# Two layers of linear-memory attention on one core: units of the attention loaded ahead, and the gate's input buffers

## The chip, the cores and the metric

The kernel runs on one core of a Trainium2 chip. The metric is the time of one execution on the device in microseconds (us). The core has a matrix engine (TensorE, PE in the profile), VectorE (DVE), ScalarE (ACT), GpSimd (POOL) and SyncE (SP), which issues most transfers between the device's memory and the core's SBUF; GpSimd issues some too. Engines run their own instruction streams and meet at semaphores.

## The reference

The whole is a model of two layers on 8 batches of 512 tokens with 256 features. Layer 0 makes two causal attentions of 16 heads (one on low-rank projections with rotary terms, "ATTN"; one on scaled and mixed columns, "FFN"), and multiplies them as a gate onto the tokens:

```python
kv_d = x @ w_kv_d; q_d = x @ w_q_d                      # ATTN, on the normalised tokens
k = concat(kv_d @ w_k_u, rope(x @ w_rope_k)); q = concat(q_d @ w_q_u, rope(q_d @ w_rope_q))
out = softmax(mask(q k^T / 4)) @ (kv_d @ w_v_u) @ w_o
...
y = softmax(mask(Qf Kf^T / 4)) @ V @ Wp                 # FFN, on the same tokens
```

In the kernel the gate is `x1 = x + s * y * sigmoid(y)`, with `s` the ATTN output and `y` the FFN output. Layer 1 runs a recurrent memory over 8 segments of 64 tokens for 16 heads (its input is the normalised `x1`), and beside it a spline layer that picks for each token one of 64 tiles by the signs of its features (`sign(x) @ sign(mean(slopes))`), takes minimum and maximum over all tokens of a tile, and looks up a spline.

## The kernel before

The program has five stages, one block after another; a block ends when every engine is through, waits for transfers among them.

1. `load_layer0` (about 20 us): weights.
2. `project_layer0`: a loop over the 8 batches `b`. TensorE projects, ScalarE and GpSimd split each of four tensors (q and k of ATTN, q and k of FFN) into three bf16 parts (`split_hi`, `take_hi`, `split_mid`, `take_mid`), SyncE stores 24 pieces of them (L339) and two of the values (L342) to the device's memory. ScalarE may write a part again only once its last store has landed (L425 of `split_hi` waits for `stored`). VectorE normalises the next batch (`moments`, `scale`) and multiplies the rotary terms (`rope`), one batch ahead of TensorE.
3. `attend_layer0`: 64 units `u` (4 heads of one batch, ATTN and FFN in turn). A unit needs seven loads (`Units.load`, L146, L149, L152) into one of `NSLOT` = 8 slots: three of q, three of k, one of the values. TensorE runs two units ahead with the scores (L746), VectorE takes row maxima (L852), TensorE computes turned scores (L768), ScalarE exponentials. For its maxima each slot's k tile needs 12 rows of ones and zeros (partitions 96 to 107), which are written once for all (L523); loads write partitions 0 to 95.
4. `gate_layer0`: a loop over batches. SyncE loads for batch `b` the attention's outputs `oT` and the inverse sums (`load(b)`, 8 transfers L944 and L945, 256 KB each), GpSimd multiplies them (`scale`, L1018), TensorE projects (L1065), VectorE gates (L1210, L1213), GpSimd adds `x` (L1045) and takes powers for the normalisation (L1023, L1025), VectorE normalises (L1239). Two stages behind come signs, scores (L1103), the choice of the tile (L1263 and on) and its look-up. The signs of the slopes are summed, made signs, stored to memory and loaded again as columns (L981, L984); `make_member` (L1250 to L1253) multiplies them into the score matrix. The order of GpSimd is written by hand: `x1(b)`, first power of batch `b - 1`, `scale(b + 2, FFN)`, second power, `scale(b + 2, ATTN)`.
5. `recur_layer1`: the recurrence.

The early loads are in a table in `project_layer0`; in the stage's SyncE loop, after the stores of batch `b`, units `EARLY[b]` are loaded:

```python
EARLY = {3: (0, 1), 4: (2, 3), 5: (4, 5), 6: (6, 7)}
```

Of the kernel before, what the change touches and what calls it, by code (L numbers as in the profile page):

```python
# [125 lines left out]
class Units:  # L126


    NSLOT, N_LOAD = 8, 7

# [145 lines left out]
def project_layer0(nc, ps, seen, w, cst, col, A, units, parts_dram, v_dram):  # L276
# [3 lines left out]
    with ExitStack() as ctx:  # L280
# [29 lines left out]
        EARLY = {3: (0, 1), 4: (2, 3), 5: (4, 5), 6: (6, 7)}  # L310
# [166 lines left out]
        def _(dve):  # L477
# [20 lines left out]

            def rope(turn, p, n):
                at = 4 * n  # L500
                dve.wait_ge(rope_psum, upto(turn, p, 2, n + 1))
                if not (early(turn) and p == 0):

                    dve.wait_ge(rope_full, upto(turn, p, 2, n - 1))
                nc.vector.tensor_tensor(rc[n][:, :], ps[:, at + 1, :], cst[:, slice(*col["rope_c"])], ALU.mult)
                done = nc.vector.tensor_tensor(rs[n][:, :], ps[:, at + 2, :], cst[:, slice(*col["rope_s"])], ALU.mult)
                done.then_inc(rope_terms, 1)

            def batch(turn, p, last):
                if not last:  # L510
                    moments(turn, p + 1)
                rope(turn, p, 0)
                if not last:

                    dve.wait_ge(xt_psum, upto(turn, p, 1, 1))
                    scale(turn, p + 1)
                rope(turn, p, 1)

            by_pairs(dve, normalise, batch)
            nc.vector.memset(units.behind[:, 0:S - P], 0.0)  # L520
            nc.vector.tensor_copy(units.behind[:, S - P:S], cst[:, slice(*col["mask_qk"])])
            for n in range(units.NSLOT):
                last = nc.vector.tensor_copy(  # L523
                    units.ks[n][STACK:STACK + MROWS, :, :],
                    cst[STACK:STACK + MROWS, slice(*col["own_max"])].unsqueeze(2).broadcast_to([MROWS, GH, S]))
            last.then_inc(behind_set, 1)
            dve.wait_ge(behind_set, 1)
# [86 lines left out]
def attend_layer0(nc, ps, w, cst, col, A, units, o_dram, inv_dram, wqk_dram, wv_dram):  # L614
# [18 lines left out]
    with ExitStack() as ctx:  # L633
# [30 lines left out]
        def _(sp):  # L664
# [12 lines left out]

            for u in range(NU):
# [195 lines left out]
def gate_layer0(nc, ps, w, cst, col, cst_cols2, A, o_dram, inv_dram, want_dram, x1_dram, xt_dram, xn_dram, pack_dram, ends_row):  # L874
# [4 lines left out]
    N_LOAD = 2 * KC  # L879
    NT = NBLK * NTILE  # L880
    with ExitStack() as ctx:
        t = Scope(nc, ctx, cleared=True)
        x, x1 = ([t.sb(f"g_{n}{p}", [P, NBLK, HID]) for p in range(PAR)] for n in ("x", "x1"))
        oT, sums = ([[t.sb(f"g_{n}{p}{kind}", [P, KC, S]) for kind in range(2)] for p in range(PAR)] for n in ("oT", "sum"))
# [25 lines left out]
        loaded = [[t.sem(f"g_loaded{p}{kind}") for kind in range(2)] for p in range(PAR)]  # L910
# [24 lines left out]
        def _(sp):  # L935
# [3 lines left out]
            def load(b):  # L939
                q = b % PAR  # L940
# [35 lines left out]
            load(1)  # L976
            sp.wait_ge(inverted, 1)
# [7 lines left out]
            def load_next(b):  # L985
                sp.wait_ge(y_projected, b + 1)
                sp.wait_ge(s_projected, b + 1)
                if b + PAR == B - 1:
                    sp.wait_ge(inverse_out, 32)
                load(b + PAR)  # L990

            load_next(0)
            for b in range(B + 2):
                if b < B:
# [6 lines left out]
                if b + 1 + PAR < B:  # L1001
                    load_next(b + 1)
# [9 lines left out]
        def _(pool):  # L1012
# [3 lines left out]
            def scale(b, kind):  # L1016
                pool.wait_ge(loaded[b % PAR][kind], 16 * N_LOAD * (b // PAR + 1))
                nc.gpsimd.tensor_tensor(oT[b % PAR][kind][:, :, :], oT[b % PAR][kind][:, :, :],  # L1018
                                        sums[b % PAR][kind][:, :, :], ALU.mult).then_inc(scaled, 1)
# [37 lines left out]
        def _(pe):  # L1057
            ident = cst[:, slice(*col["ident"])]

            def project(b, kind, projected):  # L1060
                wo = w["o_a"] if kind == ATTN else w["o_f"]
                bank = 2 if kind == ATTN else 0
                for k in range(NBLK):
                    for c in range(KC):
                        last = nc.tensor.matmul(ps[:, bank + k // 2, (k % 2) * HID:(k % 2 + 1) * HID],  # L1065
                                                oT[b % PAR][kind][:, c, k * P:(k + 1) * P], wo[:, c, :], start=(c == 0), stop=(c == KC - 1))
# [126 lines left out]
        def _(dve):  # L1193
# [108 lines left out]
            for b in range(B + 2):  # L1302
                if b == 1:
                    make_member()
# [881 lines left out]
```

## Time and profile before

| | |
|---|---|
| median of three runs | 2823.19 us (2815.02 to 2824.31) |
| the profiled execution, whole | 2823.49 us |
| its span, first to last instruction | 2821.5 us |
| PE / DVE / ACT / POOL busy | 2512.3 / 1964.1 / 1586.9 / 745.5 us |
| projection, from the first store to the end of its block | 59.1 to 297.8 us |
| attention | 297.8 to 972 us |
| gate | 972 to 1190.7 us |
| recurrence | 1190.7 to 2821.5 us |

An engine's busy time is no bound by itself, since the stages have different limits: a stage has to be read in a window of its own. A timeline row gives the start, the time covered, the engine, line and tiles, and in square brackets how long the engine was idle before and who released it. `SPq` is SyncE's queue; its rows are the issuing of transfers, not their duration. PEclk is the granted clock of TensorE, as a share of the full one.

### The profile page before, as it was taken

The numbers are of one execution on the slowest core, as the hardware profiler recorded it, in microseconds if no ns is written. First come the engines' busy times: TensorE is split into PE (matmuls) and PEld (weight loads), VectorE is DVE, ScalarE is ACT, GpSimd is POOL, SyncE is SP. The second block draws the span as 40 slices with busy tenths as digits, with TensorE's granted clock in tenths as the row PEclk, the third lists the DMA queues.
The fourth block names the chain that finished last, engine by engine and source line by source line (L and its number), as shares of the span: only waits on it lengthen the run. The fifth ranks groups of instructions, "written<-read, shape, count | busy, mean of one in ns | idle before, by whom it ended". The sixth has DMA issues, their size and how long they took to land.

```text
span 2821.5 us, 50075 instructions
## 1 busy us (share of the span) xinstructions
PE 2512.3 (89%) x17700; PEld 1886.5 (67%) x17700; DVE 1964.1 (70%) x6385; ACT 1586.9 (56%) x2877; POOL 745.5 (26%) x875
## 2 busy tenths in 40 slices
PE   4886699999999667499999999999999999999998
PEld 2442233333333255378888889999999999999997
DVE  3424677777777349778898887777676777767675
ACT  2553477777777423255655665555555555555553
POOL 3776265521111245111111111111111111111111
PEclk9887799999999878599999999999999999999999
DMA  2576355633333166321112211011101002010100
GB/s 82 170 196 185 105 187 185 186 116 110 107 104 89 50 208 250 124 110 61 43 52 75 87 44 48 21 40 55 53 23 40 24 23 86 22 41 23 40 12 10
DMA packets 142933, 246.03 MB, mean 87 GB/s; under 512 B 29792, under 2 KB 102624, under 8 KB 137568
## 3 DMA queue, kind: packets, MB, share of 16 engines
q1 hardware_dynamic: 128736, 215.02, 24.0%
q0 software_dynamic: 13952, 27.82, 3.1%
q8 instruction: 144, 2.36, 0.4%
q14 instruction: 101, 0.83, 0.1%
HBM read 158.13 MB, written 84.62 MB: 86 GB/s over the span
## 4 chain that ended last, share of the span: by engine, by line
PE 47%; DVE 7%; ACT 2%; issue 2%; DMA 0%; POOL 0%; SPq 0%; DVEq 0%; POOLq 0%
PE ps L1591 11%; PE ps L1684 7%; PE ps L1667 6%; PE ps L1655 6%; PE ps L1577 6%; PE ps L1644 4%; PE ps L1626 2%; PE ps L1613 2%; PE ps L1674 2%; PE ps L1635 2%; DVE m_delta L1919 1%; DVE m_mem L1928 1%; ACT m_eq L1767 0%; DVE m_sk L1874 0%; DVE m_rowmax L1883 0%
## 5 line engine op out<-in xcount | busy, mean ns | idle before, releaser
L852 DVE CUSTOM_DVE_ANT_0 a_masked<-ps,a_behind 128x128 bf16<-128x128 f32 (+3 forms) x1024 | 446.4, 487 | 143.7 <-PE ps L746 142.0
L1591 PE MATMUL ps<-m_xT,m_wqk 128*128 128x512 f32 x1536 | 422.4, 411 | 11.7 <-DVE m_own L2093 10.4
L834 ACT ACTIVATE a_p<-ps 128x1024 f32<-128x1024 f32 (+2 forms) x384 | 337.9, 881 | 163.5 <-PE ps L771 161.9
L1543 POOL TENSOR_TENSOR m_pr<-m_near,m_prec 128x512 f32<-128x512 f32 x128 | 133.5, 1043 | 807.0 <-DVE m_prec L1893 807.0
L1795 ACT ACTIVATE m_am<-ps,m_rd 64x128 f32<-64x128 f32 x896 | 262.6, 356 | 91.5 <-DVE m_rd L1914 88.9
L1591 PEld LDWEIGHTS ps<-m_xT,m_wqk 128*128 128x128 f32 x1536 | 271.7, 190 | 59.0 <-DVE m_own L2093 10.7
L746 PE MATMUL ps<-a_k,a_q 96*128 96x128 bf16 (+3 forms) x1024 | 234.7, 311 | 83.7 <-DVE a_rowmax L852 51.7
L1667 PEld LDWEIGHTS ps<-m_delta,m_kn 128*128 128x128 f32 x1792 | 236.4, 191 | 40.9 <-DVE m_delta L1919 12.7
L1667 PE MATMUL ps<-m_delta,m_kn 128*128 128x129 f32 x1792 | 241.9, 277 | 16.7 <-ACT m_am L1795 12.8
L1928 DVE TENSOR_TENSOR m_mem<-m_mem,ps 128x258 f32<-128x258 f32 x448 | 184.2, 423 | 97.2 <-PE ps L1667 91.2
L1655 PE MATMUL ps<-m_mem,m_sg 128*128 128x129 f32 x1792 | 239.9, 276 | 12.7 <-DVE m_mem L1928 12.5
L746 PEld LDWEIGHTS ps<-a_k,a_q 96*128 96x128 bf16 x1024 | 67.3, 98 | 274.0 <-DVE a_rowmax L852 221.5
L1684 PE MATMUL ps<-m_wo,m_at 128*128 128x256 f32 x1024 | 244.0, 392 | 2.1 <-DVE m_at L1936 2.1
L1919 DVE SCALAR_TENSOR_TENSOR m_delta<-ps,m_rd,m_v 64x128 f32<-64x128 f32 x768 | 236.2, 347 | 13.5
L693 POOL DMA_DIRECT2D outs<-a_o x256 | 128.5, 509 | 427.2 <-ACT a_o L821 415.3
L1684 PEld LDWEIGHTS ps<-m_wo,m_at 128*128 128x128 f32 x1024 | 231.9, 306 | 2.3 <-issue 2.3
L1655 PEld LDWEIGHTS ps<-m_mem,m_sg 128*128 128x128 f32 x1792 | 218.2, 191 | 17.7 <-DVE m_mem L1928 17.2
L768 PE MATMUL ps<-a_q,a_k 108*128 108x512 bf16 (+3 forms) x1024 | 228.8, 303 | 1.0 <-ACT a_p L834 1.0
L1539 POOL COPY m_sg<-m_sk 128x512 f32<-128x512 f32 x128 | 81.5, 637 | 541.8 <-DVE m_sk L1874 541.8
L1787 ACT ACTIVATE m_at<-ps,m_share 128x512 f32<-128x512 f32 x128 | 88.0, 687 | 228.8 <-PE ps L1644 228.8
L1577 PE MATMUL ps<-m_wv,m_xT 128*128 128x512 f32 x768 | 194.8, 402 | 0.0
L786 PE MATMUL ps<-a_p,a_v 128*17 128x512 f32 (+3 forms) x2048 | 192.0, 448 | 2.4 <-ACT a_o L821 2.4
(247 smaller groups left out, 4576.3 us busy)
## 6 DMA issues: line engine op xcount, KB each, us to landing
m_xT<-xt_dram SPq DMA_DIRECT2D x32, 1024.0 KB, 5.1
parts<-p_part SPq DMA_DIRECT2D x192, 128.0 KB, 2.8
a_q<-parts SPq DMA_DIRECT2D x64, 192.0 KB
a_k<-parts SPq DMA_DIRECT2D x64, 192.0 KB
values<-p_v SPq DMA_DIRECT2D x16, 544.0 KB
a_v<-values SPq DMA_DIRECT2D x64, 136.0 KB
outs<-a_o POOLq DMA_DIRECT2D x256, 34.0 KB, 2.2
a_q<-parts SPq DMA_DIRECT2D x64, 128.0 KB
```

What stands on the lines that cost most here:

```text
L746: last = nc.tensor.matmul(ps[:, bank, h * wide:(h + 1) * wide], qs[slot][0:STACK, h0 + h, k * P:(k + 1) * P], ks[slot][0:STACK, h0 + h, 0: ...
L768: nc.tensor.matmul(ps[:, bank, h * wide:(h + 1) * wide], ks[slot][0:STACK + MROWS, h0 + lo + h, k * P:(k + 1) * P], qs[slot][0:STACK + MRO ...
L834: nc.scalar.activation(pt[u % 2][:, h0:h0 + n, START[k]:START[k + 1]], src, ACT.Exp, scale=float(HD) ** -0.5).then_inc(exp_done, 1)
L852: last = nc.vector.tensor_tensor_reduce(masked[:, to:to + wide], ps[:, 4 + at % 2, h * wide:(h + 1) * wide], behind[:, S - wide:S], 1.0, - ...
L1577: last = nc.tensor.matmul(out, lhsT, rhs, start=(i == 0), stop=(i == len(pairs) - 1))
L1591: last = nc.tensor.matmul(ps[:, bank, :], weights, x, start=(c == 0 and n == 0), stop=(c == KC - 1 and n == 2))
L1655: last = nc.tensor.matmul(region(0, WB)[:, h, :], sg[n.par][h][:, s // 2, 2 * (s % 2):2 * (s % 2) + 2, :].rearrange("p a c -> p (a c)"), m ...
L1667: last = nc.tensor.matmul(region(0, WB)[:, h, :], kn[n.par][:, h, s // 2, :], delta[s % 2][:, h, :], start=True, stop=True)
L1684: last = nc.tensor.matmul(ps[:, 4, 0:HID], heads[:, :, i], wo[:, i, :], start=(i == 0), stop=(i == NJ - 1))
L1795: last = nc.scalar.activation(am[n.par][half, s // 2, h, :], region(0, DK, half)[:, h, :], ACT.Copy, scale=rd[half, h:h + 1])
L1919: last = nc.vector.scalar_tensor_tensor(delta[s % 2][half, h, 0:DK], region(0, DK, half)[:, h, :], rd[half, h:h + 1], v[n.par][half, s // ...
L1928: nc.vector.tensor_tensor(mem[:, hs, :], mem[:, hs, :], region(0, WB)[:, hs, :], ALU.subtract).then_inc(mem_ready, 1)
```

## The change

It has three parts. (1) Only units 0 and 1 are loaded during the projection, one after batch 3 and one after batch 4; units 2 to 7 are loaded at the start of the attention's SyncE program. (2) The maxima rows of slot `b` are written by VectorE at the end of batch `b` of the projection, in place of eight at once at its end. (3) In the gate `oT` and `sums` get three buffers each in place of two: `load(2)` is issued right behind `load(1)`, and in the loop `load(b + 3)` stands at the head of iteration `b`; and `make_member` runs on VectorE behind `normalise(0)` in place of ahead of `gate(1)`.

```diff
@@ class Units
-    NSLOT, N_LOAD = 8, 7
+    NSLOT, N_LOAD, N_EARLY = 8, 7, 2
@@ project_layer0
-        EARLY = {3: (0, 1), 4: (2, 3), 5: (4, 5), 6: (6, 7)}
+        EARLY = {3: (0,), 4: (1,)}
...
+            def set_own(n):
+                nc.vector.tensor_copy(
+                    units.ks[n][STACK:STACK + MROWS, :, :],
+                    cst[STACK:STACK + MROWS, slice(*col["own_max"])].unsqueeze(2).broadcast_to([MROWS, GH, S])).then_inc(behind_set, 1)
...
                 rope(turn, p, 1)
+                set_own(turn * PAR + p)
...
-            for n in range(units.NSLOT):
-                last = nc.vector.tensor_copy(
-                    units.ks[n][STACK:STACK + MROWS, :, :],
-                    cst[STACK:STACK + MROWS, slice(*col["own_max"])].unsqueeze(2).broadcast_to([MROWS, GH, S]))
-            last.then_inc(behind_set, 1)
@@ attend_layer0, SyncE
+            for u in range(units.N_EARLY, NSLOT):
+                units.load(sp, u)
             for u in range(NU):
                 sp.wait_ge(pv_ready, u + 1)
@@ gate_layer0
-    N_LOAD = 2 * KC
+    N_LOAD, N_IN = 2 * KC, 3
...
-        oT, sums = ([[t.sb(f"g_{n}{p}{kind}", [P, KC, S]) for kind in range(2)] for p in range(PAR)] for n in ("oT", "sum"))
+        oT, sums = ([[t.sb(f"g_{n}{p}{kind}", [P, KC, S]) for kind in range(2)] for p in range(N_IN)] for n in ("oT", "sum"))
...
             load_x(1)
             load(1)
+            load(2)
             sp.wait_ge(inverted, 1)
...
             def load_next(b):
                 sp.wait_ge(y_projected, b + 1)
                 sp.wait_ge(s_projected, b + 1)
-                if b + PAR == B - 1:
+                if b + N_IN == B - 1:
                     sp.wait_ge(inverse_out, 32)
-                load(b + PAR)
-
-            load_next(0)
+                load(b + N_IN)
+
             for b in range(B + 2):
+                if b + N_IN < B:
+                    load_next(b)
...
-                if b + 1 + PAR < B:
-                    load_next(b + 1)
@@ gate_layer0, VectorE
-                if b == 1:
-                    make_member()
                 if b < B:
                     gate(b)
...
                     normalise(b - 1)
+                if b == 1:
+                    make_member()
```

Line numbers of the changed kernel are 1 to 5 higher than those of the kernel before. Three places show the new order.

SyncE's queue before, from the last of unit 7's loads through the stores of batch 7 (L339, L342) to the block's end and the first load of the attention (unit 8, behind a wait for unit 0's end):

```order
L146 DMA a_q<-parts 16x2048
L149 DMA a_k<-parts 16x2048
L152 DMA a_v<-values 128x272
L339 DMA parts<-p_part 8x16x512 x12
L339 DMA parts<-p_part 16x8x512 x12
L342 DMA values<-p_v 128x4x272 x2
L280 UNCONDITIONAL_BRANCH
L663 UNCONDITIONAL_BRANCH
L146 DMA a_q<-parts 48x2048
```

The same place now: stores of batches 5, 6 and 7 with no unit between them, the block's end, and at once the loads of unit 2:

```order
L342 DMA values<-p_v 128x4x272 x2
L339 DMA parts<-p_part 8x16x512 x12
L339 DMA parts<-p_part 16x8x512 x12
L342 DMA values<-p_v 128x4x272 x2
L339 DMA parts<-p_part 8x16x512 x12
L339 DMA parts<-p_part 16x8x512 x12
L342 DMA values<-p_v 128x4x272 x2
L280 UNCONDITIONAL_BRANCH
L664 UNCONDITIONAL_BRANCH
L146 DMA a_q<-parts 48x2048
L149 DMA a_k<-parts 48x1x2048
L146 DMA a_q<-parts 32x2048
```

The 42 loads of units 2 to 7 have moved across the block's end; those of units 0 and 1 stayed in the projection, now behind one batch each.

SyncE's queue in the head of the gate before: the eight loads of batch 1, the inverse sums of batch 7 (L979), the signs out (L981) and back (L984):

```order
L944 DMA g_oT<-outs 128x1x512
L945 DMA g_sum<-inverse_sums 128x1x512
L944 DMA g_oT<-outs 128x1x512
L945 DMA g_sum<-inverse_sums 128x1x512
L944 DMA g_oT<-outs 128x1x512
L945 DMA g_sum<-inverse_sums 128x1x512
L944 DMA g_oT<-outs 128x1x512
L945 DMA g_sum<-inverse_sums 128x1x512
L979 DMA inverse_sums<-g_last_sums 128x64 x2
L981 DMA want_dram<-g_slope_sum 64x4
L984 DMA g_want<-want_dram 128x1 x2
```

Now the eight loads shown are those of batch 2, behind the same eight of batch 1; then the sums and the signs, and the first load of batch 3:

```order
L947 DMA g_oT<-outs 128x1x512
L948 DMA g_sum<-inverse_sums 128x1x512
L947 DMA g_oT<-outs 128x1x512
L948 DMA g_sum<-inverse_sums 128x1x512
L947 DMA g_oT<-outs 128x1x512
L948 DMA g_sum<-inverse_sums 128x1x512
L947 DMA g_oT<-outs 128x1x512
L948 DMA g_sum<-inverse_sums 128x1x512
L983 DMA inverse_sums<-g_last_sums 128x64 x2
L985 DMA want_dram<-g_slope_sum 64x4
L988 DMA g_want<-want_dram 128x1 x2
L947 DMA g_oT<-outs 128x1x512
```

So the way of the signs starts eight transfers later, and the transfers of batch 2 start before it, not behind it.

VectorE in the head of the gate before, from `gate(0)` (L1210, L1213) over `make_member` (L1250 to L1253) to `gate(1)` and the first normalised batch (L1239):

```order
L1210 TENSOR_TENSOR g_g<-ps,g_e 128x1024
L1213 TENSOR_TENSOR g_g<-ps,g_g 128x1024
L1250 MEMSET g_one_row 1x128
L1251 CAST g_rank<-g_cst 1x72
L1253 TENSOR_TENSOR g_member<-g_cst,g_want 128x144
L1210 TENSOR_TENSOR g_g<-ps,g_e 128x1024
L1213 TENSOR_TENSOR g_g<-ps,g_g 128x1024
L1217 BN_STATS g_stats<-g_x 128x6 x4
L1223 BN_AGGR g_mv<-g_stats 128x2 x4
L1239 TENSOR_SCALAR g_xn<-g_x,g_mv,g_rstd 128x256 x4
L1217 BN_STATS g_stats<-g_xn 128x6 x4
```

Now:

```order
L1213 TENSOR_TENSOR g_g<-ps,g_e 128x1024
L1216 TENSOR_TENSOR g_g<-ps,g_g 128x1024
L1220 BN_STATS g_stats<-g_x 128x6 x4
L1226 BN_AGGR g_mv<-g_stats 128x2 x4
L1242 TENSOR_SCALAR g_xn<-g_x,g_mv,g_rstd 128x256 x4
L1220 BN_STATS g_stats<-g_xn 128x6 x4
L1226 BN_AGGR g_mv<-g_stats 128x2 x4
L1253 MEMSET g_one_row 1x128
L1254 CAST g_rank<-g_cst 1x72
L1256 TENSOR_TENSOR g_member<-g_cst,g_want 128x144
L1249 TENSOR_TENSOR g_xT<-ps,g_xT 128x1024
```

Here `gate(1)` stands first, and `make_member` behind `normalise(0)` and ahead of `take_lo(0)` (the last row).

## Rows read from the trace of the kernel before

**Rows 1.** The page of the kernel before: the span.
```profile
span 2821.5 us, 50075 instructions
```

**Rows 2.** Windows by stage: stretch, length, busy time of engines, granted clock, DMA share, GB/s.
```profile
141.53:168.88 27.35, 24.14 (x68) 13.24 (x68) 10.41 (x17) 15.16 (x22) 20.75 (x13) 0.87 0.81 221
168.88:201.94 33.06, 28.21 (x82) 16.67 (x83) 10.01 (x18) 16.44 (x24) 23.73 (x15) 0.81 0.70 196
201.94:237.84 35.90, 29.27 (x81) 14.57 (x80) 9.25 (x16) 15.91 (x24) 21.82 (x13) 0.86 0.66 187
237.84:269.07 31.23, 24.05 (x60) 11.20 (x58) 8.23 (x8) 12.46 (x21) 18.11 (x10) 0.84 0.68 192
269.07:297.84 28.77, 0.00 (x0) 0.00 (x1) 14.59 (x7) 4.13 (x7) 11.10 (x4) 0.52 0.59 178
...
972.00:1059.18 87.18, 46.70 (x184) 37.26 (x184) 32.62 (x74) 15.43 (x22) 37.29 (x26) 0.74 0.63 198
1059.18:1190.68 131.50, 82.11 (x396) 63.28 (x396) 113.88 (x269) 39.34 (x62) 48.90 (x47) 0.72 0.50 186
```

**Rows 3.** Timeline of SyncE's queue, projection stage: start, length, instruction.
```profile
141.53 15.34 SPq L339 DMA_DIRECT2D parts<-p_part  x24
...
168.44 0.40 SPq L317 DMA_DIRECT2D p_x<-in_x  x1
...
269.07 22.24 SPq L339 DMA_DIRECT2D parts<-p_part  x24
291.36 1.20 SPq L342 DMA_DIRECT2D values<-p_v  x2
```

**Rows 4.** Timelines of VectorE and ScalarE in two loaded batches; idle time before in brackets.
```profile
181.30 1.41 DVE L481 BATCH_NORM_STATS2 p_stats<-p_x 128x6 f32<-128x256 f32 x4 [11.68 <-DMA p_x<-in_x]
...
252.86 1.06 ACT L426 ACTIVATE p_part<-p_full 128x1024 bf16<-128x1024 f32 x1 [8.85 <-DMA parts<-p_part]
```

**Rows 5.** Lines L523 and L380: duration ns min/median/max, first and last start.
```profile
L523 DVE CAST a_k<-cst x8: 1216/3098/3141, 263.9 to 282.4; 12x2048 bf16<-12x2048 f32 x8
...
L380 POOL TENSOR_TENSOR p_rest<-p_full,p_part x32: 2119/2127/3102, 47.3 to 274.1; 128x1024 f32<-128x1024 f32 x32
```

**Rows 6.** Timelines of TensorE and SyncE's queue at the start of the attention.
```profile
297.87 1.01 PE L746 MATMUL ps<-a_k,a_q 96*128 96x128 bf16 x6 [30.25 <-PEq L114]
...
315.85 1.06 PE L746 MATMUL ps<-a_k,a_q 96*128 96x128 bf16 x6
...
324.41 0.61 PE L746 MATMUL ps<-a_k,a_q 96*128 96x128 bf16 x6
...
343.31 0.31 SPq L146 DMA_DIRECT2D a_q<-parts  x1
...
353.25 0.31 SPq L146 DMA_DIRECT2D a_q<-parts  x1
```

**Rows 7.** Timeline of SyncE's queue, head of the gate.
```profile
1000.10 0.62 SPq L981 DMA_DIRECT2D want_dram<-g_slope_sum  x1
1008.76 0.80 SPq L984 DMA_DIRECT2D g_want<-want_dram  x2
1009.67 0.60 SPq L944 DMA_DIRECT2D g_oT<-outs  x1
```

**Rows 8.** Timelines of GpSimd and VectorE, head of the gate.
```profile
1008.22 2.34 POOL L1018 TENSOR_TENSOR g_oT<-g_oT,g_sum 128x1024 f32<-128x1024 f32 x1 [2.16 <-DMA g_sum<-inverse_sums]
...
1018.00 2.34 POOL L1018 TENSOR_TENSOR g_oT<-g_oT,g_sum 128x1024 f32<-128x1024 f32 x1 [5.12 <-DMA g_sum<-inverse_sums]
1024.17 2.34 POOL L1018 TENSOR_TENSOR g_oT<-g_oT,g_sum 128x1024 f32<-128x1024 f32 x1 [3.83 <-DMA g_sum<-inverse_sums]
...
1011.20 1.85 DVE L1253 TENSOR_TENSOR g_member<-g_cst,g_want 128x144 bf16<-128x144 f32 x1 [11.41 <-DMA g_want<-want_dram]
...
1030.25 1.38 DVE L1239 TENSOR_SCALAR g_xn<-g_x,g_mv,g_rstd 128x256 f32<-128x256 f32 x4 [11.60 <-POOL g_rstd L1025]
...
1037.79 1.23 DVE L1213 TENSOR_TENSOR g_g<-ps,g_g 128x1024 f32<-128x1024 f32 x1 [0.69 <-PE ps L1065]
```

More of the change, by code:

```diff
@@ L517, in batch @@
                 rope(turn, p, 1)
+                set_own(turn * PAR + p)
             by_pairs(dve, normalise, batch)
-            nc.vector.memset(units.behind[:, 0:S - P], 0.0)
-            nc.vector.tensor_copy(units.behind[:, S - P:S], cst[:, slice(*col["mask_qk"])])
-            for n in range(units.NSLOT):
-                last = nc.vector.tensor_copy(
-                    units.ks[n][STACK:STACK + MROWS, :, :],
-                    cst[STACK:STACK + MROWS, slice(*col["own_max"])].unsqueeze(2).broadcast_to([MROWS, GH, S]))
-            last.then_inc(behind_set, 1)
-            dve.wait_ge(behind_set, 1)
+            nc.vector.memset(units.behind[:, 0:S - P], 0.0).then_inc(behind_set, 1)
+            nc.vector.tensor_copy(units.behind[:, S - P:S], cst[:, slice(*col["mask_qk"])]).then_inc(behind_set, 1)
+            dve.wait_ge(behind_set, B + 2)
         @block.tensor
@@ L909, in gate_layer0 @@
         sums_in, inverted, inverse_out = (t.sem("g_" + n) for n in ("sums_in", "inverted", "inverse_out"))
-        loaded = [[t.sem(f"g_loaded{p}{kind}") for kind in range(2)] for p in range(PAR)]
+        loaded = [[t.sem(f"g_loaded{p}{kind}") for kind in range(2)] for p in range(N_IN)]
         x_in, x1_out, xt_out, xn_out, pack_out = ([t.sem(f"g_{n}{p}") for p in range(PAR)] for n in ("x_in", "x1_out", "xt_out", "xn_out", "pack_out"))
@@ L939, in load @@
             def load(b):
-                q = b % PAR
+                q = b % N_IN
                 for kind in (FFN, ATTN):
@@ L1016, in scale @@
             def scale(b, kind):
-                pool.wait_ge(loaded[b % PAR][kind], 16 * N_LOAD * (b // PAR + 1))
-                nc.gpsimd.tensor_tensor(oT[b % PAR][kind][:, :, :], oT[b % PAR][kind][:, :, :],
-                                        sums[b % PAR][kind][:, :, :], ALU.mult).then_inc(scaled, 1)
+                pool.wait_ge(loaded[b % N_IN][kind], 16 * N_LOAD * (b // N_IN + 1))
+                nc.gpsimd.tensor_tensor(oT[b % N_IN][kind][:, :, :], oT[b % N_IN][kind][:, :, :],
+                                        sums[b % N_IN][kind][:, :, :], ALU.mult).then_inc(scaled, 1)
             def inv_std(b, n):
@@ L1065, in project @@
                         last = nc.tensor.matmul(ps[:, bank + k // 2, (k % 2) * HID:(k % 2 + 1) * HID],
-                                                oT[b % PAR][kind][:, c, k * P:(k + 1) * P], wo[:, c, :], start=(c == 0), stop=(c == KC - 1))
+                                                oT[b % N_IN][kind][:, c, k * P:(k + 1) * P], wo[:, c, :], start=(c == 0), stop=(c == KC - 1))
                 last.then_inc(projected, 1)
```

## The prediction

> **What bounds the kernel now.** I took the page's span first [rows 1]: 2821.5 us; the profiled execution lasted 2823.49 us, so 2.0 us lie around the span, and it stands 0.3 us above the median of the runs. Busy shares say little, so I then cut the program into windows by stage [rows 2]. The recurrence, the last 1631 us, is untouched by the change, and starts when the gate ends. So does each stage wait for the whole of the one before it: what the projection or the gate loses at its own end comes off the total in full, and what is gained inside counts only if it reaches that end.
>
> Projection: see the windows of batches 3 to 7, each from the first store of its parts to the next one's [rows 2]. Batch 3 takes 27.35 us; the first units are loaded behind its stores. Then come 33.06, 35.90, 31.23 us, and batch 7 with the end of the block 28.77 us, in which TensorE has nothing to do. VectorE and ScalarE are busy for about a third and half of such a window: neither is the bound of a loaded batch. Who is late I read in SyncE's queue and in the two rows of waits. Batch 3's stores take 15.34 us to issue, batch 7's 22.24 us [rows 3]. Behind batch 3 come units 0 and 1 and the tokens of a coming batch, whose load is issued at 168.44 and landed at 181.3, when VectorE starts on them: some 12.9 us [rows 3, 4]. In a later batch ScalarE waits 8.85 us for stores of the parts to land before it may write the next ones [rows 4]. So the transfers of the units hold up stores and inputs, and the stage with them.
>
> Gate: in its later part VectorE is busy 113.9 of 131.5 us, in the first three batches 32.6 of 87.2 us [rows 2]. In this head GpSimd waits for the inputs of batch 2 (5.12 us for FFN, 3.83 us more for ATTN), and VectorE waits 11.60 us for the power that stands behind them on GpSimd [rows 8]. Those inputs were late because SyncE issued their loads at 1009.67, behind the way of the signs to memory and back (1000.10 to 1008.76) [rows 7].
>
> **The change part by part.**
>
> Projection. With two units less the queue keeps its room. One unit after batch 3 and one after batch 4 I take as free: two units plus the values in front of them held the tokens up until 181.3; counted from the end of the stores of batch 3 (156.9, its row's start plus length) that is 24.4 us for all of it, less about 4 us for values: some 10 us a unit. One unit alone ends at about 171, 2 us into the next batch's stores, and those take only 15.3 of 27.35 us to issue, so that they have 12 us of room. So batches 4, 5 and 6 should each take 27.35 us: batch 7 starts at 168.88 + 3 x 27.35 = 250.9, not 269.07. Its stores then need 15.3 us instead of 22.24, to 266.3; from the values' issue to the first product of the attention it is 297.87 - 291.36 = 6.5 us [rows 3, 6], so that product stands at 272.8. **Term 1: 25.0 us earlier.** If instead the cost of units is in proportion, eight cost these 25 us, two keep 6.3 us, and the term is 18.7 us; this is the lower bound. The upper bound is 27 us, if the last batch's compute, which has nothing to prepare for a next one, lets the stores go faster.
>
> Maxima rows. Eight writes of 12x2048 leave the end, where SyncE's stores ran 8 us beyond them (the last starts at 282.4, the values go out at 291.36) [rows 3, 5]: nothing gained by that. Each now stands behind a batch's rotary terms on VectorE, ahead of its statistics of tokens that have only just landed. Alone one costs 1.22 us, beside GpSimd's work 3.10 us, and GpSimd's subtraction then 3.10 instead of 2.13 us [rows 5]. Queued behind it on VectorE are the statistics, which GpSimd needs only some 15 us later; GpSimd itself is idle 27.35 - 20.75 = 6.6 us a batch [rows 2], and that takes up its extra 1 us. I count zero; were all on the path, it would be 8 x 3.1 = 25 us.
> The Trainium skill, "SBUF — State Buffer", section "SBUF: two separate sides", says that VectorE and GpSimd hold a shared pair of ports as an exclusive lock and that the loser blocks for the whole instruction. By that rule each write could hold GpSimd for its full length, or be held for a 2.1 us subtraction. The rows agree that they hinder each other (1.22 against 3.10 us); it leaves my sum where it is as long as GpSimd's spare time covers it.
>
> Attention. Its first product is for units 0 and 1, which are there. Unit 2 is first used 18.0 us after the start (315.85), unit 3 at 26.5 us (324.41), and then one each 9.94 us (the issue of loads behind each finished unit, 343.31 and 353.25) [rows 6]: unit 7 at about 26.5 + 4 x 9.94 = 66.3 us. Loads go out from the start; at 10 us a unit, they land at 10, 20, 30 ... 60 us. Always ahead, by 8 us for unit 2 and 6 us for the others. In the steady state one unit is loaded each 9.94 us beside GpSimd's weight traffic without a wait, so the rate can't be much worse. **Term 2: 0**, bounds 0 and +6 us (12 us a unit: the last one lands at 72).
> TensorE's granted clock was 0.52, its lower level of 1.2 GHz, in the 28.8 us without work ahead of the attention [rows 2]. It will be without work for some 14 us now and I expect the same slow start; nothing is gained or lost in it.
>
> Gate. Load(2) is issued at about 998, right behind load(1), of which the second kind lands at 1008.2. SyncE issued load(2) at 1009.67 and it served GpSimd at 1018.00 and 1024.17 [rows 7, 8]. GpSimd waited 2.16 us for that second kind after a multiplication of 2.34 us: 4.5 us a kind in a full queue, and load(2) should be in at about 1013 and 1018. GpSimd's second multiplication moves from 1024.17 to about 1018, and `normalise(0)`, 6.1 us behind it (1030.25), to 1024.2. The signs go out only behind load(2): out at 1010 (a load takes some 10 us of a full queue), back at SyncE at about 1018.5 (the same 8.7 us as before), landed at 1021 (1011.20 - 1008.76 = 2.4 us). `make_member`, 2.1 us of work, stands behind `normalise(0)` and its statistics, at 1027.4: not late, and ahead of the scores. Before, it cost nothing either, since `gate(1)` waited for the projection of batch 1. Late next is load(3), issued when the signs are back, 1019, and landed at +8.3 and +14.5 us as load(2) was, at 1027.5 and 1033.5, with the tokens of batch 2 behind it, since `load_next` now stands ahead of them in SyncE's queue. They would be in at about 1037, 3 to 4 us ahead of where batch 2's x1 ran before. `gate(2)` (its second product at 1037.79 before) moves to 1032, later steps gain 4 to 4.5 us, and from batch 3 on VectorE sets the pace as before. **Term 3: 4.4 us earlier**, bounds 0 (tokens and stores behind the loads eat it) and 7.
>
> Sum: 2823.5 - 25.0 - 0 - 4.4 = 2794.1; against the median 2793.8. I forecast 2794 us.
>
> **The rivals.**
>
> A. The two units that are left still disturb: each costs its share. For it speaks that batch 3's own unit loads, begun in a gap, hit batch 4's stores; against it that a single one ends before they start. Time: 2823.5 - 18.7 - 4.4 = 2800.4.
>
> B. The gate's gain is eaten by tokens and stores queued behind earlier loads, the rest holds: 2823.5 - 25 = 2798.5. For it: by my own sum the tokens of batch 2 land just when GpSimd wants them, so each us more in the queue is lost; against: the loads that stand ahead of them are those that GpSimd waited for.
>
> C. The writes of maxima rows lengthen each batch. If GpSimd's spare time is at the wrong place, 1 us (its subtraction) comes on each of 8 batches: 2802; if the whole 3.1 us, the gain of the projection is gone, 2819: within 0.3% of before.
>
> D, on the slower side: the attention starves at its start. Units land at P us each and the last of the six is used at 66.3 us, so it decides from P = 11 us on; each us more costs 6 us. To lose the 29.4 us of the other terms and another 8.5, P must be 17.4 us: 2823.5 + 9 = 2832. For it: the seven loads of a unit occupy the transfer queues unevenly, since one took 10 us although the share in use was 0.81 only [rows 2]; against it the steady state, 9.94 us a unit without a wait.
> The Trainium skill, "DMA: Bandwidth & Descriptors", section "Why a DMA increments its semaphore by 16 and not by 1", says that a transfer runs on as many of the 16 engines as divide the slowest dimension of both sides; the k loads begin with a broadcast of 3 and of 2 copies, which would put them on 3 and 2 engines. By that rule they can't be spread over more engines by issuing them together, as rival D has it; that two units needed some 20 us agrees with it.
>
> **How the numbers follow.** Forecast as summed, 2788 to 2798: 0.55. A 0.12; B 0.12; C 0.09 (0.05 of it at about 2802, 0.04 near no change); D 0.08, of which 0.04 slower than before, 0.02 near no change and the rest between 2797 and 2815; a larger gain, below 2788, 0.04. The range for 8 in 10 takes in the forecast, A, B and the light form of C, and at the low end both upper bounds (27 + 7 us, 2789.5) with a little for what starts better than I see: 2786 to 2807. A measurement of this kernel tells about 0.3%, 8.5 us, from no change. Faster 0.90, same 0.06 (C and D), slower 0.04 (D).
>
> **What would show it.** Windows between first stores: 27.4 us for all eight batches; then term 1 is right. A wait of ScalarE for stores of parts above 1 us, or the statistics of tokens waiting over 5 us behind batch 3 or 4, is A. GpSimd's subtraction longer and TensorE's batch above 27.4 us is C. TensorE's L746 waiting for a load in the first 80 us of the attention is D. In the gate, `normalise(0)` stood 58.3 us behind the stage's start and should stand at 52.2, and the stage should last 214.3 us instead of 218.7. Wrong I would be above all if GpSimd were still waiting for load(3) or for tokens when batch 2's turn comes, or if the last batch's stores were not limited by the queue.

## The result, and the profile after

Median of the changed kernel 2798.98 us (5 runs, 2793.97 to 2804.20), before 2821.22 us (5 runs): ratio 0.9921, 95% interval 0.9909 to 0.9932. Forecast was 2794.0, range 2786 to 2807. The gain is 22.2 us where 29.4 were summed up, and the trace shows that this is no rounding: one term came out larger, one about as forecast, and the one set at zero cost 8.9 us.

The page of the changed kernel, its span:
```profile
span 2797.9 us, 50068 instructions
```
Its windows by stage, as in [rows 2]: batches 3, 4, 5 (up to the point where SyncE goes on with batch 6's stores), 6, 7 with the end of the block (the first three from the load of tokens, 0.4 us ahead of the first store); attention; head of the gate; rest of the gate. After stretch and length come the busy times of TensorE, its weight loads, VectorE, ScalarE and GpSimd, granted clock, DMA share, GB/s.
```profile
141.50:168.85 27.35, 24.14 (x68) 13.22 (x68) 12.26 (x18) 15.27 (x23) 21.65 (x13) 0.87 0.67 206
168.85:196.18 27.33, 24.12 (x68) 13.20 (x68) 12.26 (x18) 15.25 (x23) 21.65 (x13) 0.87 0.69 208
196.18:213.93 17.75, 16.48 (x46) 9.59 (x47) 4.79 (x11) 9.12 (x14) 12.26 (x6) 0.83 0.66 213
213.93:239.84 25.91, 22.71 (x66) 12.71 (x65) 10.46 (x9) 14.60 (x22) 20.24 (x13) 0.87 0.55 166
239.84:269.68 29.84, 12.67 (x42) 7.04 (x40) 7.66 (x7) 11.47 (x18) 19.88 (x10) 0.78 0.58 181
269.68:952.67 682.99, 607.14 (x5056) 257.05 (x5056) 496.35 (x2312) 488.97 (x512) 220.68 (x377) 0.96 0.43 127
952.67:1035.78 83.11, 45.70 (x184) 36.52 (x184) 29.80 (x74) 15.44 (x22) 37.64 (x26) 0.77 0.61 189
1035.78:1167.28 131.50, 82.05 (x396) 63.13 (x396) 113.84 (x269) 39.38 (x62) 48.83 (x47) 0.72 0.53 197
```
Read it against [rows 2]: batches 3 and 4 now take 27.3 us each, with a unit loaded in each. From batch 5 on nothing stands between two batches' stores, so SyncE turns to the next ones early and waits for the parts; there the marks that can be compared are the issues of the values, 27.7, 27.2, 25.9 and 25.0 us apart (batches 3 to 7). TensorE starts on the attention at 269.72 in place of 297.87: 28.2 us earlier. The gate's head is 83.1 us and not 87.2; its rest is 131.5 us in both. But the attention lasts 683.0 us. Before it lasted 972.00 - 297.87 = 674.1 us [rows 2, 6]. Balance of the two profiled spans: -28.2 + 8.9 - 4.1 - 0.2 (recurrence) = -23.6 us, and 2821.5 - 2797.9 is that.

SyncE's queue at the end of the projection, to be held against [rows 3]:
```profile
239.84 23.68 SPq L339 DMA_DIRECT2D parts<-p_part  x24
263.56 1.21 SPq L342 DMA_DIRECT2D values<-p_v  x2
```
Where the 8.9 us of the attention went: measured on VectorE from one unit's `a_mrest` (L862, before L859) to the next one's, the second step takes 9.26 us where it took 8.70 before, the next 13 take 9.94 us as before, and then one takes 20.67 us. The unit at this place took 12.32 us before, not 9.94: it is the one with the inversion, and each eighth one behind it takes 12.3 us in both kernels. So the step costs 8.35 us, and with the 0.56 at the start that is the 8.9. The rows of that step, now and before:
```profile
426.24 0.18 DVE L862 SCALAR_TENSOR_TENSOR a_mrest<-a_rowmax,a_mp 128x16 f32<-128x16 f32 x1
446.91 0.18 DVE L862 SCALAR_TENSOR_TENSOR a_mrest<-a_rowmax,a_mp 128x16 f32<-128x16 f32 x1
```
```profile
453.92 0.17 DVE L859 SCALAR_TENSOR_TENSOR a_mrest<-a_rowmax,a_mp 128x16 f32<-128x16 f32 x1
466.24 0.18 DVE L859 SCALAR_TENSOR_TENSOR a_mrest<-a_rowmax,a_mp 128x16 f32<-128x16 f32 x1
```
Inside it stand, on VectorE and TensorE:
```profile
434.98 0.95 DVE L869 RECIPROCAL a_sums<-a_sums 128x128 f32<-128x128 f32 x1 [8.12 <-DMA a_sums<-outs]
436.78 1.19 PE L749 MATMUL ps<-a_k,a_q 96*128 96x256 bf16 x3 [9.47 <-DVE a_rowmax L855]
```
VectorE stands 8.12 us before the inversion of batch 0's sums (`INVERT_AT`, unit 15), because their load has not landed; the scores' maxima are queued behind it, and TensorE waits 9.47 us for them. SyncE's queue ahead of it (start, time of issue):
```profile
309.85 0.42 SPq L152 DMA_DIRECT2D a_v<-values  x1
...
397.42 2.30 SPq L146 DMA_DIRECT2D a_q<-parts  x1
...
406.94 2.39 SPq L146 DMA_DIRECT2D a_q<-parts  x1
...
415.18 0.47 SPq L152 DMA_DIRECT2D a_v<-values  x1
415.83 2.27 SPq L672 DMA_DIRECT2D a_sums<-outs  x2
418.15 2.77 SPq L146 DMA_DIRECT2D a_q<-parts  x1
```
`load_sums(0)` comes behind the seven loads that the same pass of the loop issues. SyncE goes from unit to unit without a gap up to 438.27: single loads take up to 4.6 us to issue (before, in this stretch, at most 1.5). My reading is that the queue then takes a load only when there is room; no run here shows the room itself. The last load of unit 8 goes out 50.3 us behind the attention's first product, where before it was 38.8 us (336.70 - 297.87): 11.4 us late. The last load of a unit goes out at 309.85 and, eleven units on, at 415.18: 9.58 us a unit, where the attention uses one each 9.94 us. So in this trace the queue makes good 0.36 us a unit, and in others less (below). Issue and landing of this pair of loads:
```profile
L672 SPq DMA_DIRECT2D a_sums<-outs x2: 594/1116/1637, 415.8 to 417.5; - x2
...
DMA to landing us min/median/max: 3.6/10.5/17.4
```
One landed in 3.6 us, the other in 17.4; before, the same pair took 2.6 and 8.3 us. Counted from the attention's first product, the later load goes out 7.9 us later than before and takes 9.1 us longer; 9.0 of these 17.0 us were slack, and the rest is the wait.

### The profile page after: what moved, and what is told of

It is laid out like the page before. It is cut to its first block, busy times and chain, and to the rows that moved or that the text cites. A ratio compares the mean times of both kernels' runs of the same rounds, so it can differ in the third digit from the quotient of the medians.

```text
span 2797.9 us, 50068 instructions
## 1 busy us (share of the span) xinstructions
PE 2506.7 (90%) x17700; PEld 1885.6 (67%) x17700; DVE 1961.2 (70%) x6385; ACT 1589.9 (57%) x2877; POOL 749.6 (27%) x875
## 4 chain that ended last, share of the span: by engine, by line
PE 47%; DVE 7%; ACT 2%; issue 2%; DMA 0%; POOL 0%; SPq 0%; DVEq 0%; POOLq 0%
PE ps L1594 11%; PE ps L1687 7%; PE ps L1670 6%; PE ps L1658 6%; PE ps L1580 6%; PE ps L1647 4%; PE ps L1629 2%; PE ps L1616 2%; PE ps L1677 2%; PE ps L1638 2%; DVE m_delta L1922 1%; DVE m_mem L1931 1%; ACT m_eq L1770 0%; DVE m_sk L1877 0%; DVE m_rowmax L1886 0%
## 5 line engine op out<-in xcount | busy, mean ns | idle before, releaser
L1658 PE MATMUL ps<-m_mem,m_sg 128*128 128x129 f32 x1792 | 239.9, 276 | 12.6 <-DVE m_mem L1931 12.3
```

The source lines that it names most:

```text
L1658: last = nc.tensor.matmul(region(0, WB)[:, h, :], sg[n.par][h][:, s // 2, 2 * (s % 2):2 * (s % 2) + 2, :].rearrange("p a c -> p (a c)"), m ...
```

## The experiments

All are edits of the changed kernel unless said otherwise, timed in turn with the kernel before on the same chip. Stages, in us, from each one's profiled execution; the limits are the first product of the attention, SyncE's first load of the gate, its first of the recurrence and the span. The last column is the ratio of the times to before, with its 95% interval. Each stage stands in one trace. Nine of these kernels have the projection of the changed one, and they start the attention at 267.7 to 270.3 us; the two with the projection of before start it at 297.9 and 299.4. So a difference of up to about 2.6 us in that column tells nothing.

| kernel | attention starts | attention | gate | recurrence | median | ratio |
|---|---|---|---|---|---|---|
| before | 297.9 | 674.1 | 218.7 | 1630.8 | 2821.22 | 1 |
| changed | 269.7 | 683.0 | 214.6 | 1630.6 | 2798.98 | 0.9921 [0.9909, 0.9932] |
| units and rows only | 270.3 | 682.1 | 216.9 | 1629.6 | 2803.61 | 0.9942 [0.9922, 0.9962] |
| gate only | 299.4 | 673.7 | 215.5 | 1633.5 | 2820.46 | 0.9995 [0.9983, 1.0007] |
| first inversion later | 270.3 | 683.2 | 214.2 | 1634.5 | 2803.16 | 0.9924 [0.9906, 0.9942] |
| seven ahead | 267.7 | 671.8 | 212.3 | 1630.4 | 2794.69 | 0.9907 [0.9875, 0.9940] |
| six ahead | 268.9 | 673.0 | 211.3 | 1630.8 | 2785.90 | 0.9866 [0.9852, 0.9881] |
| sums on GpSimd's queue | 270.2 | 673.9 | 209.8 | 1633.2 | 2788.80 | 0.9885 [0.9866, 0.9903] |
| four early | 268.7 | 673.0 | 207.9 | 1630.5 | 2786.93 | 0.9873 [0.9849, 0.9898] |
| six ahead, sums on GpSimd | 268.2 | 673.3 | 210.6 | 1631.2 | 2785.98 | 0.9871 [0.9850, 0.9893] |
| six ahead, signs first | 268.1 | 672.9 | 214.3 | 1630.7 | 2785.90 | 0.9868 [0.9841, 0.9895] |
| rows at the end | 272.9 | 685.2 | 212.0 | 1633.1 | 2804.50 | 0.9933 [0.9916, 0.9951] |
| member first | 268.7 | 685.7 | 216.2 | 1630.0 | 2807.25 | 0.9945 [0.9929, 0.9962] |

My theory, Q: the sums' load is late because SyncE's own queue is behind by two units' loads (the trace above has it 11.4 us behind at unit 8, little more than one). Rival, E: the 16 DMA engines are full there, and any small load would be late.

**First inversion two units later.**
```diff
-                if u >= INVERT_AT and (u - INVERT_AT) % PER == 0:
+                if u == INVERT_AT + 2 or (u > INVERT_AT and (u - INVERT_AT) % PER == 0):
```
and `store_inverse(0)` two units later likewise.

> The changed kernel, with VectorE's first inversion of sums (batch 0) and the store behind it two units later; the transfers stay as they are. Theory Q (the 42 loads of units 2 to 7 fill the queue, the sums of batch 0 land late behind them, and VectorE waits 8.1 us for them in one place): the wait goes, the attention is 674.5 us and not 683.0, the whole about 2790.5 in place of 2799. Theory R (the attention lost 8 us for another reason, and the wait for the sums only shows where): it waits elsewhere, the attention stays at 680 to 683.

The time did not move to what I expected of Q; the wait turned up elsewhere, which is what I had put down to R. VectorE's inversions of batches 0 and 1, and SyncE's loads for batch 1:
```profile
447.24 0.94 DVE L871 RECIPROCAL a_sums<-a_sums 128x128 f32<-128x128 f32 x1
...
518.16 0.95 DVE L871 RECIPROCAL a_sums<-a_sums 128x128 f32<-128x128 f32 x1 [10.29 <-DMA a_sums<-outs]
```
```profile
499.69 0.84 SPq L152 DMA_DIRECT2D a_v<-values  x1
500.72 2.89 SPq L672 DMA_DIRECT2D a_sums<-outs  x2
503.65 0.58 SPq L146 DMA_DIRECT2D a_q<-parts  x1
```
Batch 0 no longer waits (447.24 has no bracket), and batch 1 waits 10.29 us instead. In the changed kernel the first stall had given the queue time to catch up (batch 1's inversion has no wait there); without it SyncE issues without a gap up to 521.53. The 0.36 us a unit of the changed kernel isn't met here: the last load of a unit goes out at 311.14, 419.35 and 499.69, that is 9.84 us a unit over the same eleven and 10.04 us over the next eight, against 9.94 of use, so nothing was made good on the way to batch 1. Six kernels have this queue, and over those eleven units the pace goes with the wait that follows: 9.58 us and a wait of 8.1 us (changed), 9.85 and 9.2 (units and rows only), 9.90 and 9.7 (rows at the end), 9.98 and 10.1 (member first); here 9.84 and 10.3, eight units later. The sixth, with the sums on GpSimd's queue, has 9.83 and no wait. What the edit left out was the cause: it moved the meeting point, not the lateness. So R's forecast came true without R's reason: the wait for the sums is the loss, and the next runs show it by taking it away.

**Six and seven units ahead.** At most six (seven) of the eight slots are loaded or under way:
```diff
-            for u in range(units.N_EARLY, NSLOT):
+            AHEAD = 6
+            for u in range(units.N_EARLY, AHEAD):
...
-                if u + NSLOT < NU:
-                    units.load(sp, u + NSLOT)
+                if u + AHEAD < NU:
+                    units.load(sp, u + AHEAD)
```


> The changed kernel with six units ahead in the attention in place of eight: units 2 to 5 loaded at its start, then unit u + 6 behind unit u. Theory Q: there is less in the queue when the sums of batch 0 are asked for, the wait of 8.1 us goes or falls below 2 us, about 2791. Rival: with a smaller lead a unit (5 or 6) comes late by some us at its first scores; then 2795 or more.

> Changed kernel, with at most seven units loaded or under way in place of eight (eight slots stay). Theory Q: at the start of the attention SyncE has five units to load and not six; with 9.5 us a unit in the queue against 9.94 of a unit, the sums' load for batch 0 stands behind some 8 to 9 us less of loads than with eight, landing near 425 to 427 us for a reciprocal that is due at 426.9: a wait of 0 to 1 us, attention 673 to 675, 2789 to 2791 us. Theory E: 16 engines as full as with eight, so the wait stays near 8 us and the time at 2799 (six ahead would then have been helped by something else).

Six ahead: SyncE's queue and VectorE.
```profile
398.05 0.65 SPq L152 DMA_DIRECT2D a_v<-values  x1
404.35 0.31 SPq L146 DMA_DIRECT2D a_q<-parts  x1
...
408.03 0.42 SPq L152 DMA_DIRECT2D a_v<-values  x1
408.63 1.45 SPq L672 DMA_DIRECT2D a_sums<-outs  x2
```
```profile
426.00 0.95 DVE L870 RECIPROCAL a_sums<-a_sums 128x128 f32<-128x128 f32 x1
```
SyncE now has a gap of 5.7 us between two units (398.70 to 404.35) in which it waits for a finished unit, its loads are taken in 0.3 to 1.5 us, the sums' go out 7.2 us earlier and VectorE doesn't wait. The attention is 10.0 us shorter than in the changed kernel. Fewer slots in use, more speed. The median is 13.1 us lower; the other 3 us lie in the gate, and I have no account of them (see the end of the next section). Seven ahead has the wait gone in its profiled execution but for 0.44 us, at batch 1:
```profile
505.82 0.95 DVE L870 RECIPROCAL a_sums<-a_sums 128x128 f32<-128x128 f32 x1 [0.44 <-DMA a_sums<-outs]
```
The profiled execution was the fastest of four that go from 2784.25 to 2802.64. The two slower ones have no trace; that they had the stall is a guess. The median, 2794.69, is above the 2789 to 2791 that I expected.

**The sums' loads from GpSimd.** `load_sums` is moved word for word into GpSimd's program, behind its stores of the unit; eight units ahead stay.
```diff
             def load_sums(b):
                 for n in range(NOUT):
-                    sp.wait_ge(o_stored[n], GH * 16 * (PER // NOUT) * (b + 1))
+                    pool.wait_ge(o_stored[n], GH * 16 * (PER // NOUT) * (b + 1))
```


> Changed kernel, with the two loads of a batch's sums (unit 10 and every eighth after it) issued by GpSimd into its queue, not by SyncE behind the unit loads; the inverse's stores stay on SyncE. Theory Q (the sums stand in SyncE's queue behind the loads of two units that came late, and the queue works at the unit's own rate of 9.9 us, so it never catches up): no wait of the reciprocal in any batch, attention near 674 in place of 683, 2799 - 9 = 2790 us; SyncE's unit loads stay back to back past 440 us with nothing that waits for them. Theory E (the 16 DMA engines themselves are full there, any small load lands late): the reciprocal waits 8 us as before and the time stays at 2799. Half-way, with 3 to 5 us of wait, would say that both count.

```profile
411.44 1.11 POOL L695 DMA_DIRECT2D a_sums<-outs  x2
```
```profile
427.22 0.94 DVE L869 RECIPROCAL a_sums<-a_sums 128x128 f32<-128x128 f32 x1
```
```profile
390.00:430.00 40.00, 36.21 (x313) 15.56 (x306) 30.82 (x144) 30.54 (x32) 25.34 (x40) 1.00 0.58 189
```
(GpSimd, VectorE, window.) The wait is gone in all seven batches, with the queue of SyncE as late as ever: loads of units took up to 4.90 us to issue (at 385), and the queue caught up only at 546. This decides between Q and E. The engines were just as full: the DMA share over 390 to 430 us is 0.58 here, 0.58 in the changed kernel, 0.59 with six ahead, and 0.58 in the kernel before. The same pair of loads, in another queue, landed in time. The later one went out 5.5 us earlier (412.0 against 417.5) and landed in 5.4 us instead of 17.4; both parts are the queue's. The Trainium skill, "DMA: Bandwidth & Descriptors", section "Queues, rings and completion order", has each DMA engine take packets from its queues in turn and from one queue in order; the trace agrees (5.4 us to land in a queue without the units' loads, 17.4 behind them).

**Four units early.**
```diff
-        EARLY = {3: (0,), 4: (1,)}
+        EARLY = {3: (0,), 4: (1,), 5: (2,), 6: (3,)}
```


> Changed kernel with four units loaded early in place of two, one each behind batches 3, 4, 5 and 6. Theory Q: at the start of the attention SyncE has four units to load (up to slot 7), as with six ahead, so its queue is not late: no wait for the sums, attention near 673, and if one unit a batch still hides in the projection (its seven loads last 9.5 us, the batches of 27.4 us had room for one at batches 3 and 4) the start stays near 269.7: 2788 to 2790 us. Rival A (each unit pushes the batch's stores): batches 6 and 7 lengthen by 3 to 8 us as with eight early, attention starts at 275 to 285, and 2793 to 2803 us comes out, with the wait gone too. Theory E: wait stays, 2799 us.

SyncE's queue at batches 6 and 7:
```profile
218.88 18.66 SPq L339 DMA_DIRECT2D parts<-p_part  x24
237.58 1.18 SPq L342 DMA_DIRECT2D values<-p_v  x2
239.00 0.89 SPq L146 DMA_DIRECT2D a_q<-parts  x1
...
243.89 18.61 SPq L339 DMA_DIRECT2D parts<-p_part  x24
262.54 1.22 SPq L342 DMA_DIRECT2D values<-p_v  x2
```
A unit behind each of four batches costs the projection nothing that shows: the last values go out at 262.54 against 263.56 with two, within the spread named above. SyncE has two units less to load at the start of the attention, and the wait is gone, as with six ahead. So it was two units behind one batch that cost the kernel before its time, more than the number of units: its first pair, behind batch 3, already stretched the issue of batch 4's stores to 22.5 us, where one unit leaves 16.1. Eight units, one behind each batch, were not tried.

**Six ahead with the sums on GpSimd.**

> Six units ahead and the sums' loads on GpSimd's queue together. If both remove the same wait (theory Q) nothing is added: attention near 673, 2786 to 2788 us, the same as six ahead alone. If each removed a different part (queue order and full DMA engines), it is 3 us or more below six ahead alone.

Nothing is added to six ahead alone (2785.98 and 2785.90): both remove one and the same wait.

**Maxima rows at the end, as before.**
```diff
-                set_own(turn * PAR + p)
...
+            for n in range(units.NSLOT):
+                set_own(n)
             dve.wait_ge(behind_set, B + 2)
```


> The changed kernel with the maxima rows of all eight slots written at the end of the projection, as before the change. By the prediction (the writes cost nothing at either place) the same, 2799. Rival: the stores now end so early that the 19.8 us of writes on VectorE, from about 250 on, and the slower subtractions beside them on GpSimd, are the last thing: attention starts 3 to 6 us later, 2802 to 2805.

VectorE and GpSimd in the last batch:
```profile
247.94 19.77 DVE L500 CAST a_k<-cst 12x2048 bf16<-12x2048 f32 x8
```
```profile
255.12 3.10 POOL L385 TENSOR_TENSOR p_part<-p_rest,p_part 128x1024 bf16<-128x1024 f32 x1
258.18 3.10 POOL L380 TENSOR_TENSOR p_rest<-p_full,p_part 128x1024 f32<-128x1024 f32 x1
```
The eight writes lie 19.8 us beside the last of GpSimd's operations: its last three products and subtractions take 2.9 to 3.1 us instead of 2.1, and the one ahead of them 2.24 instead of 1.27; GpSimd ends 3.1 us later, ScalarE's last conversion starts at 261.31 and not at 258.98, the stores end later, and the attention starts at 272.87. That is 3.2 us later than in the changed kernel, and 2.6 us later than in any of the nine kernels with its projection. The rival of my expectation came out, and not the zero that followed from the prediction.

**`make_member` ahead of `gate(1)`, as before.** The edit moves only the call.

> The changed kernel with make_member back ahead of gate(1); three buffers stay. By the prediction the signs are back 22 to 23 us behind the first gate and gate(1) would now wait for them some 8 us beyond its own products: the gate stage gets 3 to 8 us longer, 2802 to 2807. Rival: GpSimd waits for inputs there anyway and hides it: 2799 to 2800.

```profile
1003.75 0.31 DVE L1256 TENSOR_TENSOR g_member<-g_cst,g_want 128x144 bf16<-128x144 f32 x1 [21.57 <-DMA g_want<-want_dram]
...
1010.38 2.37 DVE L1242 TENSOR_SCALAR g_xn<-g_x,g_mv,g_rstd 128x256 f32<-128x256 f32 x1 [2.20 <-POOL g_rstd L1028]
```
VectorE stands 21.57 us for the signs, and `normalise(0)` runs 1010.38 - 954.40 = 56.0 us behind the stage's start, against 52.0 in the changed kernel. The gate is 1.6 us longer in this trace, where I had expected 3 to 8; the median, 2807.25, is 8.3 us above the changed kernel's. The attention has 2.7 of it in the trace, with a stall of 10.1 us; where the rest lies the trace, of the fastest of the four runs, doesn't show. At `normalise(0)` the reading is plain: the later place of the signs is what lets the third buffer pay: with the buffer alone more than half of the 6 us at this point is gone again.

**The parts apart.**

> The first and second part of the change (two units early, maxima rows one slot a batch) with the gate of before. From the stage table of the changed kernel: projection 28.2 us shorter, attention 8.8 us longer by the one wait for the sums, gate as before (218.7 us). Theory of separate stages: 2821 - 19.4 = 2802 us, with the same wait of the reciprocal for the sums' load (8 to 10 us), and gate 218.7. Rival: the gate's gain was a gift of the units (SP's queue in another state when the gate starts), then the gate is near 214.6 here too and the time is 2798.

> The gate of the changed kernel alone, all else as before. Theory of separate stages: attention starts at 297.9 and lasts 674.1 as before, gate 214.6 in place of 218.7, so 2821.2 - 4.1 = 2817.1 us, a ratio of 0.9985. Rival: gate gains nothing alone, 2821 us and 218.7.

Units and rows alone: the same wait, 9.16 us. Its gate, whose code is that of before, took 216.9 us: neither the 218.7 of the one forecast nor the 214.6 of the other, and `normalise(0)` stands 56.5 us behind the stage's start there, 1.7 earlier than before. Gate alone: `normalise(0)` at +53.1 us (1026.23 - 973.10), gate 215.5 us. The medians (2803.61; 2820.46, ten runs) leave the gate's part between nothing and 5 us: its ratio's interval holds 1, and holds the 0.9985 of my forecast too. The trace shows the head shorter, the clock can't tell it from run to run.

**The signs' store ahead of the loads of batch 2**, with six ahead.
```diff
             load(1)
-            load(2)
             sp.wait_ge(inverted, 1)
...
+            load(2)
             sp.wait_ge(want_out, 16)
```


> Six units ahead (2785.9 us) and, in the gate, the loads of batch 2 issued behind the store of the wanted signs and not ahead of it, so that SyncE issues them during the 8.5 us in which it waits for that store. What it tells: whether SyncE's stand of 8.5 us (977.97 to 986.51) costs the gate anything now that three buffers are there. If it does (load of batch 3 comes 6 to 8 us earlier, its scaling waits 3.6 us for it): gate 208 to 210 in place of 211.3, 2783 us. If the loads' own time in the queue is what sets scaling: the same, 2786 us, or 2 us worse since batch 2's loads stand behind two more issues (2788 us).

The median is that of six ahead; the profiled gate is 3 us longer, not shorter. SyncE's stand of 8.5 us costs nothing that this can show.

## Why the prediction came out as it did

- *Term 1, projection: right in its mechanism, 3.2 us too small.* 28.2 us, forecast 25.0, above the upper bound of 27 by 1.2 (one trace each; the starts of equal projections spread by 2.6 us). Batches 3 and 4 are 27.3 us as written. The sum had batch 7's values go out at 266.3; they went at 263.56. The missing piece is the maxima rows, priced at nothing ("where SyncE's stores ran 8 us beyond them"). I looked at what stood behind the writes and not at what stood beside them: GpSimd's last products, on which the last stores hang. With the rows put back the start is 272.87, against my 272.8; that the two agree so closely is partly luck. For the sum had batch 7's stores issue in 15.3 us, limited by the queue; they took 23.68 us from 239.84 on, because SyncE stood there early and waited for the parts. This is one of the signs of being wrong that the prediction names: the last batch is limited by ScalarE and GpSimd, and so was open to the rows beside it.
- *Maxima rows inside the batches: right at zero.* One write takes 1.84 us there in most batches, GpSimd is busy 21.65 us a batch instead of 20.75 [rows 2], and the batch is still 27.3 us. Rival C is out in this form.
- *Rival A, out:* two units do not disturb, and not even four do.
- *Term 2, attention: this step failed.* It says "Always ahead, by 8 us for unit 2 and 6 us for the others", and that held: no product waited for a unit. What it left out is what else is in that queue. I asked only for those who wait for units. The one that came late was the small load behind them, with a deadline of its own (issued behind unit 10's turn, wanted at unit 15). "In the steady state one unit is loaded each 9.94 us ... without a wait, so the rate can't be much worse" was turned the wrong way: the rate was hardly better either, 9.58 to 9.98 us in the six kernels, so a lateness of the start lasts. Measured 8.9 us, outside the bounds 0 to +6. Rival D had the price on the right stage and the wrong waiter; its 11 us a unit never came.
- *Term 3, gate: right in its steps, its size not secured.* In the trace -4.1 us against -4.4, `normalise(0)` at +52.0 us against 52.2, and `make_member` at +55.4 us, as summed, without a wait. But with the gate of before the stage took 218.7 and 216.9 us in two traces, and the new gate alone 215.5, so 1.4 to 4.1 us of it can be the change's.
```profile
990.74 0.63 SPq L985 DMA_DIRECT2D want_dram<-g_slope_sum  x1
999.14 0.80 SPq L988 DMA_DIRECT2D g_want<-want_dram  x2
1000.05 0.60 SPq L947 DMA_DIRECT2D g_oT<-outs  x1
```
```profile
1004.67 1.38 DVE L1242 TENSOR_SCALAR g_xn<-g_x,g_mv,g_rstd 128x256 f32<-128x256 f32 x4 [6.38 <-POOL g_rstd L1028]
...
1008.02 0.28 DVE L1256 TENSOR_TENSOR g_member<-g_cst,g_want 128x144 bf16<-128x144 f32 x1
```
These answer to [rows 7, 8]. SyncE's stand for the signs is still there (8.4 us from start to start), now behind `load(2)`. Tokens of batch 2 were wanted at 1018.53 and cost 0.62 us of wait: rival B is out, narrowly, as its sum had it.
- *The total* was within 0.2% because +8.9 and -3.2 partly cancel: a right range, not a right account.

Open: why the gate is 2 to 7 us shorter in most kernels whose attention doesn't stall (207.9 to 212.3 us; once 214.3) than in the changed one (214.6). One trace each, and rows at the end, with the stall, has 212.0 too. Nothing here tells it.

## What to carry to other kernels

Ask of a queue that becomes fuller not only who waits for its large loads, but which small ones stand behind them and when each is due; a load with a near deadline belongs in a queue of its own, or ahead. Compare the queue's rate with the rate of use: at 9.6 to 10.0 against 9.94 us a lateness of 11 us isn't made good within ten units, and moving the point where it hurts only moves the stall. Before you price a stall, look what the same unit takes without it. More slots ahead are not free where the queue is shared: with six the kernel was 13 us faster than with eight, 10 us of it by the stall.

## What the hardware showed that I had not expected

- Same pair of 32 KB loads, same DMA share of 0.58 to 0.59 over 390 to 430 us: behind a full queue they took 3.6 and 17.4 us to land, behind one unit's loads 2.9 and 8.1 us, from GpSimd's queue 3.0 and 5.4 us.
- The stall costs about its wait, and an inversion has a price even without one. The unit with the inversion takes 20.67 us with a wait of 8.12, 10.75 with six ahead, and 12.32 in the kernel before, the last two without a wait. Over it TensorE's granted clock was 0.75, 1.00 and 0.86 (of the two levels, 1.2 GHz for part of the time in the first and the last), and the clock fell behind 9.47 us without work in the first. So the stall cost 9.9 us against six ahead, of which 1.9 us are TensorE's longer busy time (11.14 against 9.25), and 8.35 us against before, where the clock had fallen too. Changed, six ahead, before:
```profile
427.00:447.70 20.70, 11.14 (x81) 4.28 (x82) 8.82 (x40) 7.65 (x9) 5.99 (x9) 0.75 0.46 150
```
```profile
426.00:436.80 10.80, 9.25 (x81) 3.96 (x79) 8.50 (x39) 7.70 (x9) 5.98 (x9) 1.00 0.61 208
```
```profile
454.00:466.30 12.30, 10.75 (x82) 4.19 (x80) 8.44 (x38) 7.63 (x9) 5.97 (x9) 0.86 0.58 196
```
- VectorE's writes of 12 partitions and GpSimd's operations of 128 take turns. In the last batch of the changed kernel:
```profile
248.26 2.14 POOL L385 TENSOR_TENSOR p_part<-p_rest,p_part 128x1024 bf16<-128x1024 f32 x1
248.30 3.19 DVE L500 CAST a_k<-cst 12x2048 bf16<-12x2048 f32 x1
250.35 3.12 POOL L380 TENSOR_TENSOR p_rest<-p_full,p_part 128x1024 f32<-128x1024 f32 x1
```
  The write ends 1.09 us behind the end of GpSimd's first operation and takes 1.22 us alone; GpSimd's second ends 1.98 us behind the end of the write and takes 2.12 alone. So each stood until the other was nearly or wholly through, as the rule quoted in the prediction from the Trainium skill, "SBUF — State Buffer", section "SBUF: two separate sides", has it; the second one loses what is left of the first, here 1 to 2 us.
